# One decoder layer: attention features from projected queries and keys instead of folded weights

**Profiler page.** The page is one execution under the profiler, slowest core; times in us unless marked ns, Lnnn a source line. Parts: engine busy times, 40 slices in busy tenths (PEclk is TensorE's granted clock), DMA queues, the critical chain, the costliest instruction groups (busy, mean ns, idle before and its releaser), DMA issues.

```text
span 132.1 us, 3541 instructions; the slowest of 8 cores (130.2 to 132.1 us)
## 1 busy us (share of the span) xinstructions
PE 114.5 (87%) x1327; PEld 97.5 (74%) x1327; DVE 90.9 (69%) x241; ACT 86.9 (66%) x182; POOL 59.7 (45%) x96
## 2 busy tenths in 40 slices
PE   7792999999994977879998899999957999999961
PEld 2230898987882954857796798999957999999930
DVE  0328366566659679899979794879886678778721
ACT  3008269999999782596588558756893566766640
POOL 8408702987048320469002001558613465566650
PEclk9996579999999999999999959999996899999997
DMA  3799950000000007200000000000000000100001
GB/s 66 174 255 309 314 193 7 0 5 0 10 0 0 5 5 242 98 0 5 0 5 0 0 0 5 2 0 0 2 5 0 0 0 5 40 0 2 5 0 40
DMA packets 2417, 5.94 MB, mean 45 GB/s; under 512 B 224, under 2 KB 1632, under 8 KB 2016
## 3 DMA queue, kind: packets, MB, share of 16 engines
q1 hardware_dynamic: 2400, 5.71, 14.8%
HBM read 5.45 MB, written 0.26 MB: 43 GB/s over the span
## 4 chain that ended last, share of the span: by engine, by line
PE 55%; DVE 21%; ACT 9%; DMA 5%; issue 4%; POOL 3%; SPq 2%; POOLq 1%; DVEq 0%; ACTq 0%
PE bank L1062 12%; PE bank L1063 11%; PE bank L1064 11%; DMA att<-att_in 5%; DVE negm L838 4%; PE bank L1068 4%; PE bank L1112 4%; DVE xn L773 3%; PE bank L1304 3%; PE bank L1238 3%; ACT KB L530 1%; DVE MM L851 1%; DVE QS L831 1%; PE bank L1131 1%; ACT HMK L524 1%
## 5 line engine op out<-in xcount | busy, mean ns | idle before, releaser
L574 ACT ACTIVATE phi<-bank,rt 128x256 f32<-128x256 f32 x34 | 16.2, 475 | 12.0 <-PE bank L1064 12.0
L439 POOL TENSOR_TENSOR KS<-expf,HMK 128x256 fp32r<-128x256 f32 x18 | 13.2, 736 | 19.6 <-ACT HMK L585 19.6
L439 POOL TENSOR_TENSOR KS<-expf,HC 128x256 fp32r<-128x256 f32 x16 | 11.9, 742 | 9.7 <-ACT HC L585 9.6
L902 DVE SCALAR_TENSOR_TENSOR upm<-bank,rt,phi 128x256 f32<-128x256 f32 x22 | 10.6, 482 | 4.6 <-ACT phi L574 4.4
L554 ACT ACTIVATE PT<-bank 128x512 f32<-128x512 f32 x16 | 8.8, 599 | 3.6 <-PE bank L1238 3.6
L413 POOL TENSOR_TENSOR GATE<-raw_gate,GATE 128x384 fp32r<-128x384 f32 (+1 forms) x6 | 5.7, 973 | 11.4 <-ACT GATE L596 11.4
L912 DVE TENSOR_TENSOR expf<-upm,bank 128x256 f32<-128x256 f32 x22 | 9.3, 422 | 2.3
L1062 PE MATMUL bank<-XTH,GATE 128*128 128x256 f32 x34 | 10.9, 319 | 0.0
L838 DVE TENSOR_REDUCE negm<-bank 128x4 f32<-128x512 f32 x16 | 10.3, 683 | 0.8 <-PE bank L1218 0.6
L530 ACT ACTIVATE KB<-KS,xat 128x512 fp32r<-128x512 f32 x16 | 10.7, 717 | 0.0
L1063 PE MATMUL bank<-XTL,GATE 128*128 128x256 f32 x34 | 9.9, 291 | 0.0
(11 more groups left out here) (179 smaller groups left out, 373.6 us busy)
## 6 DMA issues: line engine op xcount, KB each, us to landing
raw_gate<-gate_in SPq DMA_DIRECT2D x1, 1088.0 KB, 12.4
raw_up<-up_in SPq DMA_DIRECT2D x1, 1088.0 KB, 14.6
raw_gate<-down_in SPq DMA_DIRECT2D x1, 1088.0 KB, 5.0
xat<-xat_in SPq DMA_DIRECT2D x1, 775.5 KB, 8.2
fold<-fold_in SPq DMA_DIRECT2D x2, 192.0 KB, 4.7
X<-x_in SPq DMA_DIRECT2D x2, 128.0 KB, 3.9
ctxT<-ctx_in SPq DMA_DIRECT2D x1, 256.0 KB, 8.6
out<-XB SPq DMA_DIRECT2D x2, 128.0 KB, 1.8
```

What stands on the lines that cost most here:

```text
L439: pool.tensor_tensor(HL[n % 4], hid[n % 4], HH[n % 4].bitcast(F32), ALU.subtract).then_inc(f_hl, 1)
L574: act.activation(silu[n % 3], gu_bank[n % 2][:, 0:LW], ACT.Silu, bias=of(rt, RT, "gate_b")[:, u:u + 1]).then_inc(f_s, 1)
L902: dve.scalar_tensor_tensor(out=dst, in0=gu_bank[n % 2][:, LW:2 * LW], scalar=of(rt, RT, "up_b")[:, u:u + 1], in1=silu[n % 3], op0=ALU.add, ...
```

**Timings so far.**

| | before |
|---|---|
| median of 3 timed runs | 136.89 us (134.28 to 137.14) |
| the profiled execution's own time | 134.02 us |
| its span on the slowest core (core 4) | 132.1 us (others from 130.2) |
| TensorE busy | 114.5 us, 87% of the span, 1327 matmuls |
| VectorE / ScalarE / GpSimd busy | 90.9 / 86.9 / 59.7 us |
| mean granted TensorE clock, all cores | 0.942 to 0.971 |
| load of the fold matrices (2 issues, 192 KB each) | 4.7 us to landing |

**Reference program.**

```python
x = x + attn(layernorm(x))                    # x: 32 x 128 x 128, 8 heads of 16
# attn, per sequence:
q, k, v = split(x @ w_qkv.T)                  # heads of 16 columns
qp = elu(q_h @ proj_h) + 1                    # proj_h: 16 x 128, 128 features per head
kp = elu(k_h @ proj_h) + 1
num = qp @ (kp.T @ v_h)                       # inside each block of 32 tokens
out_h = num / (qp @ sum(kp) + 1e-8)
return concat(out_h) @ w_out.T + b_out
# then x + cross_attention(layernorm(x), ctx), then x + experts(layernorm(x))
```

**Patch.** No folded weights are made. After the transpose of a lane's normalised tokens, `keys_queries` projects the lane's keys and queries (two `product3` of 256 columns into one bank), and ScalarE and VectorE split that result into the pair `KQ`. `features(n)` then multiplies the 32 rows of `KQ` in which a head lies (two heads share 32 rows; the other head's rows of the feature matrix are zero) with the split feature matrices `PRH`, `PRL`, as one `product3` of 512 columns; the product of ones uses the same 32 rows. Heads are taken in the order 0, 2, 4, 6, 1, 3, 5, 7. The fold input has 512 columns instead of 768 and is one load; it lies in `phi[0]`. The weights of the down projection get tiles of their own instead of `CH` and `CL`. The instruction lists around it are reordered: `cross_weights_hi` on ScalarE now stands after `features(1)`, `context_hi` after `values`.

```diff
@@ -49,7 +49,8 @@
 SHARED = 0
 
 
-FOLD = {"wqk": (0, 2 * D), "proj": (2 * D, 4 * NF)}
+FOLD = {"wqk": (0, 2 * D), "proj": (2 * D, 2 * NF)}
+HEAD_ORDER = [0, 2, 4, 6, 1, 3, 5, 7]
...
         by_query_bank = [bank[0], bank[1]]
         by_key_bank = [bank[2], bank[3]]
         out_bank = bank[4]
-        fold_bank = [bank[5], bank[6], bank[2], bank[4]]
+        kq_bank = [bank[4], bank[6]]
         proj_bank = bank[6]
         gu_bank = [bank[0], bank[1]]
...
 
-        CH = sb("CH", [P, 2 * AH, NF], F32R)
-        CL = sb("CL", [P, 2 * AH, NF], F32R)
+        PRH = sb("PRH", [P, 2, NF], F32R)
+        PRL = sb("PRL", [P, 2, NF], F32R)
...
         os_flat = sb("os_flat", [P, 4 * LW])
         expf = [sb(f"expf{i}", [P, 2 * LW])[:, :] for i in range(2)] + [os_flat[:, 0:2 * LW]]
         phi = [sb(f"phi{i}", [P, 2 * LW])[:, :] for i in range(2)] + [os_flat[:, 2 * LW:4 * LW]]
+        fold = phi[0]
...
         QS = lanes("QS", [P, XG, LW], F32R)
+        KQ = [[QS[l][:, 2 * i:2 * i + 2, :].rearrange("p g s -> p (g s)") for i in range(2)] for l in range(LANES)]
+        WQK = [HMK[:, i * 2 * D:(i + 1) * 2 * D] for i in range(2)]
...
         GATE = [sb(f"GATE{i}", [P, NU, P], F32R) for i in range(2)]
         UP = [sb(f"UP{i}", [P, NU, P], F32R) for i in range(2)]
-        WDS = [sb(f"WDS{i}", [P, D], F32R) for i in range(2)]
-        WDH, WDL = ([first[:, :]] + [t[:, u, :] for u in range(NP)] for first, t in ((WDS[0], CH), (WDS[1], CL)))
+        WD = [sb(f"WD{i}", [P, NU, D], F32R) for i in range(2)]
+        WDH, WDL = ([t[:, u, :] for u in range(NU)] for t in WD)
...
@@ -329,11 +331,8 @@
         @block.sync
         def _(sp):
...
             sp.dma_start(X[0][:, :, :], x_tiles[0]).then_inc(ld_x[0], 16)
-            for half in range(2):
-                rows = slice(half * 64, half * 64 + 64)
-                sp.dma_start(fold[rows, :], fold_in[rows, :]).then_inc(ld_fold[half], 16)
-                if half == 0:
-                    sp.dma_start(consts[:, :], const_in).then_inc(ld_id, 16)
+            sp.dma_start(consts[:, :], const_in).then_inc(ld_id, 16)
...
 
             def constants():
                 pool.memset(neg_half[:, :], -0.5).then_inc(set_half, 1)
-                pool.memset(one_rows[:, :].bitcast(F32), 1.0 / P).then_inc(set_one, 1)
+                pool.memset(one_rows[:, :].bitcast(F32), 1.0 / 32).then_inc(set_one, 1)
...
                 pool.wait_ge(down_hi, c + 1)
-                if a == SHARED:
-                    pool.tensor_tensor(WDS[1][:, :], raw_down[:, SHARED, :], WDS[0][:, :].bitcast(F32),
-                                       ALU.subtract)
-                    a = 1
-                pool.tensor_tensor(CL[:, a - 1:b - 1, :], raw_down[:, a:b, :], CH[:, a - 1:b - 1, :].bitcast(F32),
+                pool.tensor_tensor(WD[1][:, a:b, :], raw_down[:, a:b, :], WD[0][:, a:b, :].bitcast(F32),
                                    ALU.subtract).then_inc(down_lo, 1)
...
@@ -476,11 +471,15 @@
 
         @block.scalar
         def _(act):
-            def fold_hi(i, qk, half):
-                act.wait_ge(fold_ps, i + 1)
-                h0 = qk * AH + 4 * half
-                act.activation(CH[:, h0:h0 + 4, :], fold_bank[i][:, :].rearrange("p (h f) -> p h f", f=NF),
-                               ACT.Copy).then_inc(c_hi, 1)
+            def fold_weights_hi():
+                act.wait_ge(ld_fold, 16)
+                act.activation(WQK[0], of(fold, FOLD, "wqk"), ACT.Copy).then_inc(fold_hi, 1)
+                act.activation(PRH[:, :, :], of(fold, FOLD, "proj").rearrange("p (e f) -> p e f", e=2),
+                               ACT.Copy).then_inc(fold_hi, 1)
+
+            def keys_queries_hi(l):
+                act.wait_ge(kq_ps[l], 1)
+                act.activation(KQ[l][0], kq_bank[l][:, :], ACT.Copy).then_inc(kq_hi[l], 1)
...
                     hidden_hi(n - 1)
 
 
+            fold_weights_hi()
+            norm_hi(0, 0)
+            keys_queries_hi(0)
+            norm_hi(1, 0)
             value_weights_hi()
-            fold_hi(0, 1, 0)
-            fold_hi(1, 0, 0)
-            norm_hi(0, 0)
-            fold_hi(2, 1, 1)
+            features(0)
+            keys_queries_hi(1)
+            features(1)
             cross_weights_hi()
-            features(0)
-            norm_hi(1, 0)
-            features(1)
             features(2)
-            context_hi()
             values(0)
             values(1)
-            fold_hi(3, 0, 1)
+            context_hi()
             features(3)
             for c in range(0, 4):
                 gate_split_hi(c)
...
                 dve.wait_ge(xt_hi[l], k + 1)
                 dve.tensor_tensor(XTL[l][:, :], lane_t[l], XTH[l][:, :].bitcast(F32), ALU.subtract).then_inc(xt_lo[l], 1)
 
-            def fold_lo(i, qk, half):
-                dve.wait_ge(c_hi, i + 1)
-                h0 = qk * AH + 4 * half
-                dve.tensor_tensor(CL[:, h0:h0 + 4, :], fold_bank[i][:, :].rearrange("p (h f) -> p h f", f=NF),
-                                  CH[:, h0:h0 + 4, :].bitcast(F32), ALU.subtract).then_inc(c_lo, 1)
+            def query_key_weights_lo():
+                dve.wait_ge(fold_hi, 1)
+                dve.tensor_tensor(WQK[1], of(fold, FOLD, "wqk"), WQK[0].bitcast(F32), ALU.subtract).then_inc(fold_lo, 1)
+
+            def feature_weights_lo():
+                dve.wait_ge(fold_hi, 2)
+                dve.tensor_tensor(PRL[:, :, :], of(fold, FOLD, "proj").rearrange("p (e f) -> p e f", e=2),
+                                  PRH[:, :, :].bitcast(F32), ALU.subtract).then_inc(fold_lo, 1)
+
+            def keys_queries_lo(l):
+                dve.wait_ge(kq_hi[l], 1)
+                dve.tensor_tensor(KQ[l][1], kq_bank[l][:, :], KQ[l][0].bitcast(F32), ALU.subtract).then_inc(kq_lo[l], 1)
 
             def features(n):
 
...
 
             moments(0, 0)
             norm(0, 0)
+            query_key_weights_lo()
             moments(1, 0)
+            norm_lo(0, 0)
+            norm(1, 0)
+            feature_weights_lo()
+            keys_queries_lo(0)
+            norm_lo(1, 0)
             value_weights_lo()
-            fold_lo(0, 1, 0)
-            norm(1, 0)
-            fold_lo(1, 0, 0)
-            norm_lo(0, 0)
-            fold_lo(2, 1, 1)
-            norm_lo(1, 0)
             features(0)
+            keys_queries_lo(1)
             features(1)
             features(2)
-            fold_lo(3, 0, 1)
             context_parts()
             features(3)
             features(4)
...
                 for _ in range(WARM_UPS):
                     pe.matmul(bank[0][:, :], zeros, zeros.unsqueeze(1).to_broadcast([P, 4, P]), start=True, stop=True)
 
-            def fold_weights(i, qk, half):
-
-                rows = slice(64 * half, 64 * half + 64)
-                pe.wait_ge(ld_fold[half], 16)
-                pe.matmul(fold_bank[i][:, :], of(fold, FOLD, "wqk")[rows, qk * D:(qk + 1) * D],
-                          of(fold, FOLD, "proj")[rows, :], start=True, stop=True).then_inc(fold_ps, 1)
+            def keys_queries(l):
+                pe.wait_ge(xt_lo[l], 1)
+                if l == 0:
+                    pe.wait_ge(fold_lo, 1)
+                for f in range(2):
+                    w = slice((1 - f) * D, (2 - f) * D)
+                    last = product3(kq_bank[l][:, f * LW:(f + 1) * LW], WQK[0][:, w], WQK[1][:, w],
+                                    XTH[l][:, :], XTL[l][:, :])
+                last.then_inc(kq_ps[l], 1)
 
             def norm_transposed(l, k):
                 if k == 0:
                     pe.wait_ge(ld_id, 16)
-                    if l == 1:
-                        pe.wait_ge(c_lo, 1)
                 pe.wait_ge(ln_xn[l], NB * (k + 1))
                 transposes(l, xn[l]).then_inc(xt_full[l], 1)
 
...
@@ -1100,28 +1102,25 @@
                 last.then_inc(a_vp[l], 1)
 
             def features(n):
-                l, h = divmod(n, AH)
-                if h == 0:
-                    pe.wait_ge(xt_lo[l], 1)
-                if n == 0 or n == 4:
-                    pe.wait_ge(c_lo, 2 if n == 0 else 4)
+                l, s = divmod(n, AH)
+                h = HEAD_ORDER[s]
+                rows = slice(32 * (h // 2), 32 * (h // 2) + 32)
+                if s == 0:
+                    pe.wait_ge(kq_lo[l], 1)
+                if n == 0:
+                    pe.wait_ge(set_one, 3)
+                    pe.wait_ge(fold_lo, 2)
                 if n >= 3:
                     pe.wait_ge(a_phi, n - 2)
-                if n == 0:
-                    pe.wait_ge(set_one, 3)
-                pe.matmul(feat_bank[n % 3][:, :], one_rows[:, :], one_cols[:, :].to_broadcast([P, 2 * LW]),
-                          start=True, stop=False)
-                for f, i in enumerate((AH + h, h)):
-                    last = product3(feat_bank[n % 3][:, f * LW:(f + 1) * LW], CH[:, i, :], CL[:, i, :],
-                                    XTH[l][:, :], XTL[l][:, :], start=False, stop=(f == 1))
```

(54 more changed lines are left out.)

**Effect.** Slower: a run takes 11.9% more time than it did.

| | before | changed |
|---|---|---|
| median of 6 runs | 137.01 us (134.28 to 138.39) | 150.3 us (149.5 to 150.51) |
| ratio, 95% interval | | 1.1185 (1.1114 to 1.1256) |
| the profiled execution's own time | 134.02 us | 150.2 us |
| its span, slowest core | 132.1 us | 148.4 us (others from 146.0) |
| mean granted TensorE clock, all cores | 0.942 to 0.971 | 0.754 to 0.787 |

The change makes the kernel about 12% slower. (The ratio leaves out executions in which the cores of one die were held back, so it is larger than that of the medians.) No engine but TensorE is busy much longer than before (ScalarE, next to it, by 1.1 us), as the page of the changed kernel shows: busy time and share of the span, then the span in 40 slices of 3.7 us with the granted clock in tenths.

A forecast was written before the change was run, and what follows sets the result against it. TensorE and ScalarE were taken to set the pace together from about 14 to 40 us. TensorE nets 0.9 us (1.4 + 0.3 + 0.5 - 1.3), half hiding ScalarE's 1.1 us delay: 134.0 + 0.6 = 134.6; predicted 134.7 us, 80% 132.3 to 138.0.

The forecast's parts named there:

- the price of a feature: On TensorE: 0.93 us before, 4 x 0.21 = 0.84 us after, so 16 features save 1.4 us.
- Its slower outcomes: Whole kernel slower by over 2%, chance 0.28; the 80% range reached up to 138.0 us.
- delay on ScalarE: Cross-weight split moved behind features(1): gate splits start near 22.7 instead of 21.6 us, 1.1 us late, about that handed on.
- Its sum: 1.1 us delay less 0.5 us hidden by TensorE's net gain: 0.6 us slower, 134.0 + 0.6 = 134.6 us.
- The start of the features: First features still wait for a split on VectorE; start near 13.4 instead of 13.7 us, 0.3 us saved.
- Lane 1's projection: New on TensorE between features 0 and 1: six 256-column products at half clock, 0.21 us each, add 1.3 us.
- The wait for the last folded weights: TensorE's wait for weights split until 21.8 us goes, saving up to 0.5 us.
- The side-by-side products: Neighbouring features on different 32 rows overlap, freeing 3 us more on TensorE; 132 us; faster by over 2% had 0.27.
- The rest of the sum: The net 0.6 us slower: ScalarE's 1.1 us delay less 0.5 us hidden by TensorE's net gain.

**Why the prediction was wrong.**

I forecast 134.7 us (132.3 to 138.0), within 2% of the time before as the likeliest case; 150.3 us was measured.

**The step that failed** was the price of a feature: 512 columns at 0.21 us, the price of the full clock, taken over to products of 32 rows, so 0.84 us a feature. In the changed kernel a feature takes 0.72 + 3 x 0.43 = 2.0 us, for the most part because the granted clock stays at 0.50 from 8 to 78 us; at 1.00, with the idle stretches ahead of the features filled, the first one took 1.1 us (12.02 to 13.13 us). The main cause of the outcome is that low clock, and it comes from the 32 rows: with 128 rows in the same products, in the same order and with the same waits, the kernel took 137.3 us and the clock was back at 15 us; and the old kernel, with 32 rows in its feature products and nothing else changed, took 151.6 us against 133.9. The forecast counted columns and took the clock as given. Its slower outcomes rested on a delay on ScalarE of about 1 us; a loss of the clock was not among its cases. (Its sum comes to 134.6 us, the forecast says 134.7.)

The profile of the kernel before gave the warning that there was a clock to lose: it fell to 0.50 at about 11 us and came back near 18 us, while the full-height features ran. The forecast took that return for granted. The low clock also outlasts the features: from 60 to 78 us on the slowest core the products are mostly those of cross attention, the same in both kernels, and they run at 0.50 in the changed kernel, and at 1.00 in the one before (50 to 75 us there, on its slowest core). On two of the eight cores of the changed kernel the clock is back at about 63 and 64 us, on none before 60. Of the 17.4 us by which the experts start late (94.7 against 77.3 us), 11.9 have come in by the start of the last feature (55.7 against 43.8) and 5.5 after it.

The Trainium skill's page "TensorE: Matmul & The Clock Gate", Part 1, "What's actually happening", says that the gate is set by how busy the engine has recently been, that activity releases it. The trace does not agree as far as busy time means activity: from 20 to 60 us the engine is busy 40.00 of 40 us at 0.50, and in a run of the changed kernel with dummy products in the idle stretches ahead of the features, the clock on the slowest core stood at 1.00 at 12 us and was 0.50 at 15 us, with 0.02 us of idle time between; it took 150.5 us, no less.

**Point by point.**

- The start of the features, forecast at 13.4 us against 13.7, came at 12.06 us: the gain was 1.6 us, not 0.3. It is the gain of a load, which the sum did not have: the chain waits for `att`, and that lands at 8.18 instead of 9.79 us, behind a fold input of one load of 256 KB in place of two of 192. The load in the chain, before and after (start and length):

```profile
3.54 6.25 DMA att<-att_in
...
2.65 5.53 DMA att<-att_in
```

- Lane 1's projection, forecast at 1.3 us, took from 14.06 to 15.64 us, 1.6 us. It ran at half clock, as assumed; the rest lies in its first product, 0.51 us in the chain behind a 32-row product, where the others take 0.21.
- The delay on ScalarE was real: the gate splits started at 23.10 us, forecast near 22.7, before 21.58. No cost of it can be seen, since TensorE became the only limit and ScalarE was busy 3.76 of 5 us where it had been busy 4.86.
- The wait for the last folded weights went, as forecast; it is not in the chain any more. On a TensorE at half speed this is hidden in the loss.
- The side-by-side products, given as the way to a faster kernel, do happen, in another pattern: not one product of each of the 16 features is hidden, but all four products of three of them. With only the product of ones on 128 rows the pairs came apart and it took 158.5 us.
- The rest of the sum, 0.6 us slower from order and projection, can be read only from the kernel with 128 rows: 137.3 against 134.45 us (ratio 1.0234, 1.0106 to 1.0363). On six of its cores the spans are 130.1 to 133.3 us against 130.2 to 132.1; the clock falls a second time on all eight, between 42 and 44 us, and stays low until 56 and 66 us on the other two, which have 135.4 and 135.8 us. In the kernel before six of eight cores lose it once too, between 40 and 57 us. So the small sum is not contradicted on most cores, but it was not measured apart from that second fall.

**What to carry to other kernels.**

Before you shorten the contraction of a product that fills a stage, ask what the granted clock of that stage lives on: the columns, and so the time at a given clock, stay the same, but here cutting 128 rows to 32 kept the clock at half for 60 us more (until 78 us, against 18). Read the clock row of the page together with the busy row; busy 10 of 10 at half clock is a loss that busy time hides. If the short contraction is wanted, keep products of different 32 rows together so that they run side by side, since a single one gains nothing and a full-height product between them takes the pair apart. No run here shows that this, or four of them at a time, brings the clock back.

**What the runs showed of the hardware.**

- The granted clock fell from 1.00 to 0.50 between 12 and 15 us on a TensorE that was busy 2.98 of these 3 us, when 32-row products took turns with products of 128 rows and 256 columns (the changed kernel with dummy products ahead of the features, slowest core). On another core of the same execution it stayed at 1.00 until almost 20 us.
- Two products on different 32 rows and in different banks run at the same time: two features from 15.64 to 17.65 us, one alone from 12.06 to 14.06. The Trainium skill, "TensorE: Matmul & The Clock Gate", Part 3, "The mechanism", says that tiles of the array with different rows overlap; the trace agrees, two for the time of one. One 32-row product alone is no faster: 0.43 us between starts at half clock, as with 128 rows (13.01, 13.44 and 13.87 us in the kernel with 128 rows).
- Going from 32 rows to 128 costs a little: at full clock the next product starts 0.32 us after the last 32-row one (12.81, 13.13 us, with the idle stretches filled), where 0.23 us lie between two 32-row ones (12.58, 12.81); at half clock 0.55 against 0.43. With 128 rows in the features nothing is lost at that place: 0.42 us (13.87, 14.29).
- With 64 rows the eight cores of one execution disagreed: mean clocks from 0.770 to 0.839 and spans from 141.5 to 151.1 us, for the same program.
